# Nine DMAs a batch for an attention layer's pieces, operands and maxima in place of 17, and a routed group's numbers ahead of two gathers

## The diff under test

The pieces of a batch go out with three DMAs in place of one, into a layout in which queries stand one after another behind a blank slot; the operands come back with four DMAs in place of 12 (36 and 48 rows of each half, in place of 24 and 26, 4 KB a row), with all nine products of pieces in place of six; the maxima move with two DMAs in place of four and stand in rows 0 and 1 in place of 24 and 25. The two maxima pieces are stored in the order in which those two DMAs need them. On GpSimd the routed group's numbers stand ahead of the two gathers of a batch's first tile.

```diff
@@ -113,7 +113,7 @@
 def macaron(nc, x, gate_wT, gate_b, w0T, b0T, w1T, b1T, w2T, b2, wqT, wkT, wvT, woT, bo, out):
     x_dram = x.rearrange("b (p j) d -> p b j d", j=2)
     out_dram = out.rearrange("b (p j) d -> p b j d", j=2)
-    kq_dram = nc.dram_tensor("kq_pieces", [NB, 4, 2, HALF, S], BF16)
+    kq_dram = nc.dram_tensor("kq_pieces", [NB, 3 * PIECES, HALF, S], BF16)
     x_rows = [nc.dram_tensor(f"x_rows{i}", [ROWS, XCOLS], F32) for i in range(2)]
     y_rows = [nc.dram_tensor(f"y_rows{i}", [region_blocks(i) * SLOTS, P], F32) for i in range(REGION_OF[SECOND])]
     y_tokens = nc.dram_tensor("y_tokens", [2 * TOKENS + DUMP, P], F32)
@@ -912,7 +912,11 @@
 
     NJ = 4
     HG = NH // NJ
-    KP, KM = 24, 26
+
+
+    KP, KM = 0, 2
+    BLOCK = PIECES * DH
+    BLANK, Q0 = PIECES, PIECES + 1
     SCALE = float(P // NH) ** -0.5
     UR = NH
 
@@ -1028,7 +1032,7 @@
         n = NH * b + h
         if kc == 0:
             if h == 0:
-                wait(pe, m_in, 64 * (b + 1))
+                wait(pe, m_in, 32 * (b + 1))
             if not first(n, 2):
                 wait(pe, exp_done, n - 1)
         r, at = divmod(h, HH)
@@ -1042,7 +1046,7 @@
         n = UR * b + k
         if j == 0:
             if k == 0:
-                wait(pe, ops_in, 16 * 12 * (b + 1))
+                wait(pe, ops_in, 16 * 4 * (b + 1))
                 if first(b, 4):
                     wait(pe, ones_in, 32 * (b + 1))
             if not first(n, len(SA)):
@@ -1184,13 +1188,13 @@
     def act_mT(act, b):
         wait(act, mT_ready, b + 1)
         if not first(b):
-            wait(act, m_in, 64 * b)
+            wait(act, m_in, 32 * b)
         nc.scalar.activation(mT[:], ps[0:2 * NH, MISC_B, 0:P].bitcast(BF16), ACT.Copy).then_inc(mT_copied, 1)
 
     def act_project(act, b):
         wait(act, proj_ready, b + 1)
         if not first(b):
-            wait(act, pieces_out, 16 * b)
+            wait(act, pieces_out, 48 * b)
         nc.scalar.activation(kqp[:, 0, :], ps[:, misc_bank("project", b), 0:S], ACT.Copy).then_inc(p0_done, 1)
         if not first(b, VR):
             wait(act, pv_done, HG * (b - VR + 1))
@@ -1300,11 +1304,11 @@
             pool_piece2(pool, s + 1)
         if s == 0:
             pool_rstd(pool, s + 2)
-        if valid(s + 4):
-            pool_gather(pool, s + 4, 0)
         g, u = turn(s, 0)
         if u == 0:
             route["pool_rstd"](pool, GROUPS + g)
+        if valid(s + 4):
+            pool_gather(pool, s + 4, 0)
         if s > 0 and valid(s + 2):
             pool_rstd(pool, s + 2)
         if valid(s + 4):
@@ -1356,9 +1360,11 @@
         wait(dve, max_done, UR * (b + 1))
         if not first(b):
             wait(dve, mT_ready, b)
-        nc.vector.tensor_copy(mp[:, :, 0, :], nm[:]).then_inc(m_step, 1)
+        high, low = (mp[:, :, 0:2, i * HH:(i + 1) * HH] for i in range(2))
+        least = nm[:].rearrange("p c (r h) -> p c r h", r=2)
+        nc.vector.tensor_copy(high, least).then_inc(m_step, 1)
         wait(dve, m_step, b + 1)
-        nc.vector.tensor_tensor(mp[:, :, 1, :], nm[:], mp[:, :, 0, :], ALU.subtract).then_inc(m_ready, 1)
+        nc.vector.tensor_tensor(low, least, high, ALU.subtract).then_inc(m_ready, 1)
 
     def dve_otok(dve, b, pair):
         n = 2 * b + pair
@@ -1431,7 +1437,9 @@
         if b == 0:
             sp_constant_rows(sp, 0)
         wait(sp, pieces_ready, b + 1)
-        sp.dma_start(kq_dram[b, 0:3].rearrange("a i c t -> (i c) a t"), kqp[:]).then_inc(pieces_out, 16)
+        for at, i, n in ((0, 0, PIECES), (Q0, 1, PIECES), (Q0 + PIECES, 1, PIECES - 1)):
+            sp.dma_start(kq_dram[b, at:at + n].rearrange("a c t -> c a t"),
+                         kqp[i * HALF:(i + 1) * HALF, 0:n, :]).then_inc(pieces_out, 16)
 
     def sp_operands(sp, b, sl):
         wait(sp, rows_ready, UR * (b - 1) + 1)
@@ -1440,28 +1448,20 @@
                 sp_constant_rows(sp, b)
         else:
             wait(sp, cols_ready, NH * (b - 3))
-        wait(sp, pieces_out, 16 * (b + 1))
+        wait(sp, pieces_out, 48 * (b + 1))
         for r in range(2):
-            heads = slice(r * HH * S, (r + 1) * HH * S)
-            kq = kq_dram[b].rearrange("a i (d h) t -> a i d (h t)", d=DH)[:, :, :, heads]
             kv, qv = (half(t[sl], r).rearrange("p h t -> p (h t)") for t in (ka, qa))
-            at = 0
-            for n in (3, 2, 1):
-                sp.dma_start(kv[at:at + n * DH, :], kq[0:n, 0]).then_inc(ops_in, 16)
-                at += n * DH
-            at = 0
-            for piece, n in enumerate((3, 2)):
-                sp.dma_start(qv[at:at + n * DH, :], kq[piece, 1].unsqueeze(0).broadcast_to([n, DH, HH * S])).then_inc(ops_in, 16)
-                at += n * DH
-            rows = kq_dram[b].rearrange("a i (d h) t -> (a i d) (h t)", d=DH)[5 * DH:5 * DH + KM - at, heads]
-            sp.dma_start(qv[at:KM, :], rows).then_inc(ops_in, 16)
+            k, q = (kq_dram[b, at, r * HH:(r + 1) * HH] for at in (0, BLANK))
+            row, slot = NH * S, HALF * S
+            keys = bass.AP(tensor=k.tensor, offset=k.offset, ap=[[0, PIECES], [row, BLOCK], [1, HH * S]])
+            queries = bass.AP(tensor=q.tensor, offset=q.offset, ap=[[slot, PIECES + 1], [row, BLOCK], [1, HH * S]])
+            sp.dma_start(kv[BLOCK:(PIECES + 1) * BLOCK, :], keys).then_inc(ops_in, 16)
+            sp.dma_start(qv[0:(PIECES + 1) * BLOCK, :], queries).then_inc(ops_in, 16)
 
     def sp_max(sp, b, sl):
         wait(sp, mT_copied, b + 1)
-        for i in range(KM - KP):
-            for r in range(2):
-                at = NH * i + HH * r
-                sp.dma_start(half(qa[sl], r)[KP + i:KP + i + 1], mT[at:at + HH, :]).then_inc(m_in, 16)
+        for r in range(2):
+            sp.dma_start(half(qa[sl], r)[KP:KM], mT[r * NH:(r + 1) * NH, :]).then_inc(m_in, 16)
 
     def sp_step(sp, s, sl):
         if valid(s + 1):
@@ -1692,8 +1692,8 @@
             if g == 0:
                 act.wait_ge(zeros_made, 2)
             for b in range(g * NB // EARLY, (g + 1) * NB // EARLY):
-                act.dma_start(kq_dram[b, 3, 0, 0:3 * NH].rearrange("(n i) t -> n i t", i=2),
-                              no_rows[0:3 * NH // 2, :, 0:P].bitcast(BF16)).then_inc(kq_zeroed, 16)
+                act.dma_start(kq_dram[b, PIECES].rearrange("(n i) t -> n i t", i=2),
+                              no_rows[0:HALF // 2, :, 0:P].bitcast(BF16)).then_inc(kq_zeroed, 16)
         for part in range(min(LISTS)):
             route["act_cols"](act, part)
         for q in all_steps:
```

## The computation

```python
def attn(x, Wq, Wk, Wv, Wo, bo):
    left = x[..., :E // 2]
    q, k, v = ((left @ W.T).reshape(N, S, 16, 4) for W in (Wq, Wk, Wv))
    energy = jnp.einsum('nqhd,nkhd->nqkh', q, k)
    att = jax.nn.softmax(energy / 8 ** 0.5, axis=2)
    out = jnp.einsum('nqkh,nkhd->nqhd', att, v)
    return out.reshape(N, S, E // 2) @ Wo.T + bo

def ffn(x):
    logits = x @ gate_w.T + gate_b
    top_v, top_i = jax.lax.top_k(logits, 2)
    act = (x @ w0[e] + b0[e]) * silu(x @ w1[e] + b1[e])        # for each expert e
    sel = take_along_axis(act @ w2[e] + b2[e], top_i)
    return (softmax(top_v) * sel).sum()

x = x + 0.5 * ffn(layernorm(x))
x = x + attn(layernorm(x))
x = x + 0.5 * ffn(layernorm(x))
```

## Where the time went without the edit

| what | value |
|---|---|
| time, median of 3 runs | 662.13 us (661.42 to 663.11) |
| profiled execution, its own time | 662.92 us |
| its span in the profile | 661.1 us |
| granted TensorE clock, mean | 0.934 of full speed |
| PE, DVE, ACT, POOL busy | 83%, 63%, 56%, 57% |
| hardware DMA queue q1 | 53312 packets, 63.29 MB |

### Profiler output for the unedited kernel

The page is one execution under the profiler, slowest core; times in us unless marked ns, Lnnn a source line. Parts: engine busy times, 40 slices in busy tenths (PEclk is TensorE's granted clock), DMA queues, the critical chain, the costliest instruction groups (busy, mean ns, idle before and its releaser), DMA issues.

```text
span 661.1 us, 14606 instructions
## 1 busy us (share of the span) xinstructions
PE 550.3 (83%) x4465; PEld 374.5 (57%) x4465; DVE 417.8 (63%) x1578; ACT 367.4 (56%) x867; POOL 373.7 (57%) x458
## 2 busy tenths in 40 slices
PE   3449999999997687989898979989986999999940
PEld 3338888899894233334343434343434888989940
DVE  6937657334337777789797978969723744444426
ACT  2125445455552267687777767867782555655620
POOL 3777756841323655566878774624243677765650
PEclk9999999999998579799898989989996999999985
DMA  8776647675442211112222221111021475555529
GB/s 278 238 225 208 202 141 233 194 240 180 150 135 71 62 56 56 56 55 59 67 72 67 69 68 56 52 55 42 19 82 54 141 225 190 177 166 178 161 63 358
DMA packets 66155, 86.02 MB, mean 130 GB/s; under 512 B 11424, under 2 KB 46976, under 8 KB 66080
## 3 DMA queue, kind: packets, MB, share of 16 engines
q1 hardware_dynamic: 53312, 63.29, 30.2%
q0 software_dynamic: 8640, 17.97, 8.9%
q10 hardware_dynamic: 4128, 3.83, 1.7%
HBM read 31.85 MB, written 30.56 MB: 94 GB/s over the span
## 4 chain that ended last, share of the span: by engine, by line
PE 44%; DVE 11%; POOL 11%; issue 11%; SPq 11%; DMA 6%; ACT 5%; POOLq 0%; ACTq 0%; DVEq 0%
PE ps L722 19%; PE ps L736 9%; DVE attn_nm L1351 4%; PE ps L1066 3%; PE ps L1035 3%; POOL x_rows L468 3%; PE ps L711 2%; SPq L1450 2%; DMA experts_x<-x_rows 2%; POOL attn_yg L1259 2%; SPq L851 2%; SPq L1454 2%; POOL route_rstd L300 1%; ACT attn_pt L1169 1%; DMA attn_qa<-attn_mT 1%
## 5 line engine op out<-in xcount | busy, mean ns | idle before, releaser
L1351 DVE TENSOR_REDUCE attn_nm<-ps 128x2 f32<-128x512 f32 x256 | 167.3, 682 | 38.3 <-PE ps L1051 37.5
L1169 ACT ACTIVATE attn_pt<-ps 128x512 f32<-128x512 f32 x256 | 146.2, 594 | 54.4 <-PE ps L1035 52.5
L722 PE MATMUL ps<-experts_xT,experts_w 128*128 128x256 f32 x680 | 168.6, 392 | 0.0
L793 DVE SCALAR_TENSOR_TENSOR experts_act<-ps,route_cols,experts_silu 128x256 f32<-128x256 f32 x170 | 81.1, 483 | 135.1 <-ACT experts_silu L757 126.2
L468 POOL DMA_INDIRECT x_rows<-route_xn,route_rows x128 | 126.5, 988 | 69.4 <-issue 35.6
L722 PEld LDWEIGHTS ps<-experts_xT,experts_w 128*128 128x128 f32 x680 | 124.9, 194 | 14.7
L1035 PE MATMUL ps<-attn_qa,attn_ka 64*128 64x256 bf16 x512 | 100.5, 287 | 26.8 <-ACT attn_pt L1169 17.1
L757 ACT ACTIVATE experts_silu<-ps,route_cols 128x256 f32<-128x256 f32 x170 | 80.2, 473 | 74.3 <-PE ps L722 71.8
L1051 PE MATMUL ps<-attn_ka,attn_qa 64*128 64x256 bf16 x512 | 102.0, 297 | 9.5 <-DVE attn_nm L1351 6.7
L736 PE MATMUL ps<-w_table,experts_act 128*128 x680 | 99.7, 283 | 1.0 <-ACT experts_y_tokens L769 0.7
L829 POOL DMA_INDIRECT y_tokens<-experts_y_tokens,experts_to x78 | 74.7, 958 | 38.6 <-ACT experts_y_tokens L774 22.2
(11 more groups left out here) (173 smaller groups left out, 679.2 us busy)
## 6 DMA issues: line engine op xcount, KB each, us to landing
experts_w<-w_table SPq DMA_DIRECT2D x85, 256.0 KB, 2.8
experts_x<-x_rows SPq DMA_DIRECT2D x85, 132.0 KB, 2.2
y_rows<-experts_y_tokens SPq DMA_DIRECT2D x46, 128.0 KB, 2.2
x_rows<-no_rows SPq DMA_DIRECT2D x24, 132.0 KB
kq_pieces<-attn_kqp SPq DMA_DIRECT2D x16, 192.0 KB
x_rows<-route_xn,route_rows POOLq DMA_INDIRECT x128
second_y<-y_tokens SPq DMA_DIRECT2D x8, 256.0 KB, 7.0
second_y<-y_tokens ACTq DMA_DIRECT2D x8, 256.0 KB, 7.8
```

The source lines that it names most:

```text
L722: mm = pe.matmul(ps[:, q % 2 * 2 + k, w * SLOTS:(w + 1) * SLOTS], m["w"][:, q % WR, at + k * P:at + (k + 1) * P], m["xT"][:, q % 2], start ...
L793: nc.vector.scalar_tensor_tensor(out=m["act"][:, q % 2, k], in0=ps[:, q % 2 * 2 + k, SLOTS:2 * SLOTS], scalar=route["col"](part, at, CH + ...
L1169: nc.scalar.activation(pt[:, g % 2, j, :], ps[:, SBK[h % 2], :], ACT.Exp, scale=SCALE).then_inc(exp_done, 1)
L1351: nc.vector.tensor_reduce(nm[:, qc, 2 * pair:2 * pair + 2], ps[:, SA[(UR * b + k) % len(SA)], :].rearrange("p (j t) -> p j t", t=S), AX.X, ...
```

## On the chip

Change in run time: +3.8%.

The changed kernel took 686.17 us (683.84 to 691.73, 4 runs), the kernel before 662.62 us beside it: a ratio of 1.0375, 95% interval 1.0331 to 1.0419. It is slower by 23.5 us where 12 us less was forecast.

What follows compares the result with a forecast made beforehand. Attention was taken as bound in turn by the sync engine's queue, GpSimd's gathers and the engines. 10 us from the queue plus 5 us from GpSimd's order, less 3 us for waits elsewhere, made 12 us: 650 us, range 641 to 659 us.

Steps and rivals of the forecast that it cites:

- the issues would shrink by 10 of 16, 6 us a batch: Sync engine's queue in attention: 6 issues of operands and maxima for 16, at 0.60 us each, 6.0 us less a batch.
- 1.2 us had been allowed: Sync engine's queue in attention: two more piece issues give back 1.2 us a batch.
- the maxima would wait about 1 us longer behind more bytes: Attention: operands grow from 400 to 672 KB a batch in four issues, maxima queue behind them, about 1 us, an estimate.
- the path from the third piece to the landed maxima would shorten by 3.8 us: Attention steps: the sync queue's path shortens by some 3.8 us a batch, of which a step can use only part.
- only three early steps and a late one would feel this path: Attention: 3.8 us once at the start, 1.5 us in each of three early steps, 2 us at one late step (422.22).
- The way to the other side: Attention: larger operand transfers delay maxima and indirect gathers 2 us more than assumed in most of 16 steps; about 666 us.
- the routed group's numbers ahead of two gathers would bring 5 us: Routed steps: the move takes 2.28 us off the chain; half, 1.1 us, counted in each of five pairs, 5 us.
- The sum of 12 us less, 650 us: Whole kernel: 15 us gained, less 3 for work that comes to wait elsewhere, 12 us, a time of 650 us.
- 10 us had been forecast for them: Attention steps: the shorter sync queue path gives 10 us in all, over the start, three early steps and one late step.

## Review

### Why the prediction was wrong

The main cause: the kernel took 686.17 us in place of 662.62 because each of the four new operand transfers of a batch ran on too few DMA engines, as the slowest dimension of its source has only 3 or 4 elements (the pieces), and the small transfer of the maxima waited behind them. TensorE's weight loads waited 31.4 us for the maxima between 218 and 440 us, 10.1 us before, and attention ended 22.8 us later. With the blank block of the queries no longer read back the kernel still took 686.57 us. With the two source dimensions then swapped, so that the slowest one has 12 elements, with the same bytes and as many issues, the kernel went from 686.57 to 645.54 us, and the maxima landed about 3 us after their issue in place of 8. That the engines were few is read from the share of the sync engine's queue: while the maxima waited in the changed kernel, 17.7% of the 16 engines, or 2.8, moved some 74 GB/s; with the 12 rows outermost 53.2%, or 8.5, were busy in a dense stretch. Nor was each read slow for the order in which memory is read: at the same bytes a busy engine moved 23 GB/s in the slow kernel and 19 GB/s in the fast one. Which engines they were no row shows. The Trainium skill, DMA: Bandwidth & Descriptors, in "Why a DMA increments its semaphore by 16 and not by 1", states that a transfer uses the largest number of engines up to 16 that divides the slowest dimension of both sides, the lowest-numbered ones; by that rule the keys ran on 3, the queries on 4, and with the rows outermost both on 12. The share of 2.8 engines agrees with it; 8.5 fits 12 engines that do not all have rows all the time, and does not fix the number.

Step by step:

- **That the issues would shrink by 10 of 16, 6 us a batch** held. From the first operand issue to the start of the last maxima issue it took 3.60 us (222.50 to 226.10) in place of 9.62 us (220.20 to 229.82). The pieces, from the start of GpSimd's work on the third piece to the first operand issue, cost 2.1 us more (217.63 to 222.50 us in place of 217.44 to 220.20): two more issues, and a landing of 2.85 us in place of 2.09 us; 1.2 us had been allowed.
- **That the maxima would wait about 1 us longer behind more bytes** is the step that failed. They wait 8.37 us in place of 1.77 us, 6.6 us longer. The forecast set this term by the bytes (672 KB of operands a batch for 400) and the number of issues, without a row to size it, and did not ask how many engines a transfer runs on. If the 74 GB/s are three engines, each has 48 rows of 4 KB of a batch, 12 of each of four transfers; at 0.165 us a row (an estimate, from 74 GB/s over three engines) that is 7.9 us. Before the change the sync engine needed 7.5 us to issue the 12 operand transfers, and the maxima behind them landed in 1.77 us. By the rule of the Trainium skill those 12 were hardly better spread, with 36 rows on the busiest engine, about 5.9 us at the same 0.165 us (an estimate). From the first operand issue to the landed maxima it took 11.4 us before and 12.0 us after: the issues took 6.0 us less and this time did not shrink. That slow issuing had been hiding a slow transfer is the reading that fits; how long the old rows were in flight was not measured.
- **That the path from the third piece to the landed maxima would shorten by 3.8 us** turned round with it. In the first steps it went from 217.44 to 231.59 us, 14.2 us, before, and from 217.63 to 234.47 us, 16.8 us, after: 2.7 us longer (6.0 less for the issues, 2.1 more for the pieces, 6.6 more for the maxima), on a path that decides when TensorE can start the next step.
- **That only three early steps and a late one would feel this path** failed with it. After the change the maxima's transfer is on the chain in ten places through attention, where it was in four. (The row at 422.22 us that the prediction reads for the late step is the pieces' transfer; the maxima's stands at 433.98 us, with 2.80 us.)
- **The way to the other side,** larger operand transfers that hold up the maxima and the gathers by 2 us more than assumed, ending at 666 us, had the direction right and the size wrong. The maxima were held up 5.6 us more than assumed, and the gathers' median time to land went from 3.3 to 4.1 us (218 to 440 us). What made the transfers slow is not their size: with 96 KB a batch less, and the slowest dimension still 3, the kernel took 686.57 us.
- **That the routed group's numbers ahead of two gathers would bring 5 us** did not come on the kernel before: there it measured 1.0032 (0.9991 to 1.0074), and the sync engine's queue stood on the chain of the routed steps in place of the gathers. With the operands' rows outermost the kernel took 645.5 us with the new order and 650.1 us with the old one, in runs on different chips, and a routed pair of steps 32.6 us against 35.0 to 35.7 us where they differed most. So the 5 us look right where the queue is short; the intervals of the two runs overlap.
- **The sum of 12 us less, 650 us,** missed by 36 us on the kernel that it was made for. It is near what the same merge does once its transfers are spread, and in part by luck, as it had not asked for the spread. With the rows outermost, and the blank block no longer read back, the kernel took 645.54 us, 2.8% less than before; with GpSimd's old order it took 650.12 us beside 662.97 us, 12.9 us less by the transfers alone, where 10 us had been forecast for them. How much of this comes from fewer issues and how much from the better spread is open: the old 12 transfers with their rows outermost were not tried.

### What to carry to other kernels

When small transfers are merged, count the rows that the busiest DMA engine gets, over all transfers in flight, and not only the bytes: a merged transfer whose source has a repeat or a piece count of 3 or 4 outermost can be slower than the many that it replaces. If the order of partitions is free, as in a sum over them, put the long dimension outermost. A small transfer that is late after larger ones on the same queue, with a low and steady GB/s at a low busy share, was the sign of this here (some 74 GB/s at 15 to 18% of the 16 engines).

### What the runs showed of the hardware

The maxima (two transfers of 8 KB, before the change four of 4 KB) landed 1.77 us after their last issue behind 400 KB of operands issued over 7.5 us, 2.6 to 3.4 us after it behind 576 KB issued over some 3 us with the rows outermost, and 7.7 to 8.8 us after it behind the same bytes with the pieces outermost. In the first steps the time from the first operand issue to the landed maxima was 11.4, 7.2 and 11.8 us. With the rows outermost an operand issue took the sync engine a little longer, 0.74 us in place of 0.68 for the second queries' transfer of the same bytes.
